# The first silu of a step and the scaling of the forward direction change places on ScalarE

**Profile.** How to read it: one execution, slowest core, us unless ns; L and a number is a source line. 1 busy time by engine, 2 the same in 40 slices (tenths; PEclk the granted TensorE clock), 3 DMA queues, 4 the chain that set the end, 5 groups by cost and what they waited for, 6 DMA issues and landing times. The chain is left out here.

```text
span 4238.8 us, 80009 instructions
## 1 busy us (share of the span) xinstructions
PE 3252.2 (77%) x22158; PEld 2134.8 (50%) x22158; DVE 3291.7 (78%) x7179; ACT 2602.0 (61%) x6579; POOL 2973.2 (70%) x3494
## 2 busy tenths in 40 slices
PE   8999988477777677777777557777878777777877
PEld 4666567366665566666666323333433333333333
DVE  4666631388888888888888758888888888888888
ACT  3555531477777777777777535556666555656665
POOL 1333320388888888888888847777877777777788
PEclk9999955555555555555555569999999999999999
DMA  4666540555555555555555232131323232223210
GB/s 180 203 204 203 152 120 16 122 149 148 148 149 146 149 148 147 151 145 150 147 148 148 95 114 102 63 109 65 113 68 111 69 111 69 104 68 111 68 38 34
DMA packets 708931, 507.20 MB, mean 120 GB/s; under 512 B 374118, under 2 KB 670503, under 8 KB 703272
## 3 DMA queue, kind: packets, MB, share of 16 engines
q1 hardware_dynamic: 708392, 501.11, 39.3%
HBM read 312.17 MB, written 188.77 MB: 118 GB/s over the span
## 5 line engine op out<-in xcount | busy, mean ns | idle before, releaser
L1482 ACT ACTIVATE part<-pair,gate 128x128 f32<-128x128 f32 x2304 | 655.7, 369 | 627.6 <-PE pair L1382 494.1
L864 PE MATMUL pair<-t_w,v_t 55*96 55x96 f32 x8192 | 850.7, 388 | 163.2 <-ACT sv L914 131.4
L864 PEld LDWEIGHTS pair<-t_w,v_t 55*96 55x96 f32 x8192 | 754.8, 268 | 255.5 <-ACT sv L914 160.9
L813 POOL TENSOR_TENSOR rstd<-var,mhalf 96x8 f32<-96x8 f32 x384 | 764.4, 1991 | 34.9 <-DVE var L987 19.1
L922 ACT ACTIVATE y_t<-y_t,rstd 96x128 f32<-96x128 f32 x1536 | 505.7, 405 | 344.2 <-POOL rstd L813 344.2
L1663 DVE SCALAR_TENSOR_TENSOR acc<-pair,gate,acc 128x128 f32<-128x128 f32 x1728 | 605.5, 350 | 61.9
L975 DVE TENSOR_TENSOR y_t<-sv,y_t 96x768 f32<-96x768 f32 x512 | 485.7, 966 | 171.4 <-ACT sv L914 158.0
L873 PE MATMUL bank<-ident,y_t 96*128 96x96 f32 x1536 | 350.9, 383 | 344.8 <-POOL y_t L822 327.4
L1534 POOL TENSOR_TENSOR part<-part 128x256 f32<-128x256 f32 x576 | 427.1, 742 | 197.8 <-ACT part L1482 194.4
L982 DVE BATCH_NORM_STATS2 stats<-y_t 96x6 f32<-96x256 f32 x1536 | 534.5, 406 | 0.0
L1382 PE MATMUL pair<-ew_hi,tok_hi 128*128 128x512 f16 x1152 | 460.2, 400 | 94.9 <-DVE acc L1663 83.0
(11 more groups left out here) (248 smaller groups left out, 6684.6 us busy)
## 6 DMA issues: line engine op xcount, KB each, us to landing
v_s<-v_tokens SPq DMA_DIRECT2D x768, 96.0 KB
u_s<-u_tokens SPq DMA_DIRECT2D x384, 192.0 KB, 2.6
xc<-in_x SPq DMA_DIRECT2D x32, 1152.0 KB, 6.4
v_tokens<-o_v SPq DMA_DIRECT2D x192, 192.0 KB, 2.1
u_tokens<-o_u SPq DMA_DIRECT2D x192, 192.0 KB, 2.4
z_cols<-zt SPq DMA_DIRECT2D x192, 192.0 KB, 2.8
z_rows<-zt SPq DMA_DIRECT2D x192, 192.0 KB, 2.7
zc<-z_cols SPq DMA_DIRECT2D x8, 4608.0 KB, 14.6
```

The source lines that it names most:

```text
L813: nc.gpsimd.tensor_tensor(rstd[0:LINE, n % 3, :, :], var[0:LINE, n % 3, :, :], mhalf[0:LINE, 0:1].unsqueeze(2).to_broadcast([LINE, CH, 2]) ...
L864: mm = nc.tensor.matmul(out[:, :, c, :], v_t[VR * r:VR * r + VK, k % 2, o, :, c], t_w[VR * r:VR * r + VK, o * CB + c, :].rearrange("p (m d ...
L1482: last = nc.scalar.activation(part[:, s % PR, e, :], pair[1][:, s % 2, e * C:(e + 1) * C], ACT.Copy, scale=gate[:, p, s, 4 + e:5 + e])
```

**Timings so far.**

| what | value |
|---|---|
| median of 3 runs | 4242.88 us (4237.71 to 4246.01) |
| the profiled execution | 4240.75 us |
| its span, first to last instruction | 4238.8 us |
| TensorE (PE) busy | 3252.2 us, 77% |
| VectorE (DVE) busy | 3291.7 us, 78% |
| ScalarE (ACT) busy | 2602.0 us, 61% |
| GpSimd (POOL) busy | 2973.2 us, 70% |
| mean granted TensorE clock | 0.742 of full speed |

**Reference program.**

```python
uv = x @ W_in.T + b_in
u, v = jnp.split(uv, 2, axis=-1)
u = jax.nn.silu(u)
v = depthwise_conv(v, dw_w, padding=3) + dw_b        # 7 taps along the sequence
v = jax.nn.silu(v)
y = u * v
mu, var = mean(y, axis=-1), mean((y - mu) ** 2, axis=-1)
y = (y - mu) * jax.lax.rsqrt(var + EPS) * gamma + beta
return y @ W_out.T + b_out
```

**Modification.** In steps with convolution, ScalarE's program calls `scale` behind the silu of the first of the step's two groups (`o` even); in the other steps it stays at the head.

```diff
                     for s in range(HCH):
-                        if s >= 1:
-                            scale(at, k, s - 1)
-                        elif not first:
-                            scale(at.then(-1), k - 1, HCH - 1)
+                        if s < FIRST:
+                            if s >= 1:
+                                scale(at, k, s - 1)
+                            elif not first:
+                                scale(at.then(-1), k - 1, HCH - 1)
                         for o in groups_of(s):
                             if ahead >= 1:
                                 conv_out(at.then(1), o)
                             if o % 2 == 0:
+                                scale(at, k, s - 1)
                                 z_out(at, s - ZOUT)
```

**Outcome.** Run time went down by 0.89%.

| what | value |
|---|---|
| median of 4 runs, changed kernel | 4205.77 us (4196.47 to 4206.18) |
| median of 4 runs, kernel before, beside it | 4240.94 us (4237.71 to 4246.01) |
| ratio, 95% interval | 0.9911 (0.9893 to 0.9928) |
| the profiled execution, its span | 4196.47 us, 4194.6 us |
| DVE, ACT, POOL busy | 3304.5, 2599.9, 3072.4 us |

The kernel became 35 us faster, 0.9%. ScalarE's busy time is nearly unchanged (2602.0 us before); GpSimd's rose by 99 us (2973.2 before), although its instructions are the same. Of this, 48 us are its layout copies (L806, 259.3 to 307.3 us) and 41 us its powers (L813, 764.4 to 805.0 us).

A forecast was written before the change was run, and what follows sets the result against it. ScalarE's order was taken to set the pace in every other step, then GpSimd's loop. 0.7 us plus two pairs at 0.5 to 0.6, about 1.75 us per half, over 31 halves gives 54 us: 4188 us, range 4150 to 4222.

The forecast's parts named there:

- The main cause of the gain: ScalarE's order paces every other step; with the silu first, a pair falls from 8.87 to about 8.25 us.
- The next bound: After the change GpSimd bounds the steps: its loop runs back to back in 4.12 us.
- The first step with convolution: VectorE idles 2.63 us there; the second product still waits for the second silu, so only about 0.7 us returns.
- the last two steps hold double layout copies on GpSimd and gain nothing: In the last two steps of a half, GpSimd holds double layout copies, so no gain was forecast there.
- The way to the other side: First silu waits for TensorE, delaying the scaling: 0.2 us in six steps, 37 us, 4280 us; slower at 0.06.

**Why the prediction came out as it did, and where it missed.**

The change moves ScalarE's first silu of a step ahead of the scaling of the forward direction, in the eight steps (of twelve in each half image) that also run a convolution. It made the kernel 0.9% faster: 4205.77 against 4240.94 us, ratio 0.9911 (0.9893 to 0.9928). The forecast was 4188 us in a range of 4150 to 4222; direction and range held, and a third of the forecast gain (54 us) was missing. With the new order in the first six of the eight steps alone the kernel became 59 us faster; with it in the last two alone, 20 us slower.

**The main cause of the gain was as forecast.** In every other step VectorE's product had waited about 0.33 us for a silu that stood behind the scaling, which itself waited for GpSimd's power. With the silu first, the wait is gone and a step takes about 4.12 us where it had alternated between 4.12 and about 4.74. With the new order in steps 4 to 9 alone, the first six of the eight, the kernel took 4183.55 us, 59 us less than the 4242.93 us measured beside it.

**The next bound had the right size.** The forecast put it at GpSimd's back-to-back loop of 4.12 us: the power (variances to -1/2) 2.29, the sum of the two directions, a layout copy, and the gaps between them. The changed kernel's powers start 4.12 us apart in most of these steps. But VectorE stands without idle time of note in such a step too, and 0.65 us of the 4.12 is the power's lengthening when it starts just behind VectorE's product (2.29 us, against 1.64 us when it starts ahead of it). So 4.12 us is the pace of two engines that hold each other up; which of them sets it was not tried.

**The first step with convolution was sized right.** The forecast gave it 0.7 us in a half, 22 us in all, since its second product still waits for the second silu. With the new order in that step alone the kernel took 4223.3 us, 20 us less; the second product still waits 2.03 us.

**The step that failed: "the last two steps hold double layout copies on GpSimd and gain nothing".** They lose. With the new order in these two steps alone the kernel took 4263.45 us, 20.5 us more than before. By giving these steps nothing, the forecast took it without a reason that GpSimd's work in them keeps its length. Before, the two copies took 1.16 us: VectorE's product, late behind its silu, started 0.2 us before they ended. With the product on time, the second copy of step 10 (in step 11 the first) starts together with it (1501.92 and 1501.91) and takes 1.41 us instead of about 0.6, and the two take 1.97 us. The second product, starting inside that copy, takes 1.36 us instead of 0.94. Steps 10 and 11 rise from 9.27 to 10.58 us; 0.46 us of that comes back in step 0 of the next half. That the overlap is the cause, and not the place of the scaling, was shown by keeping the new order and letting VectorE wait for the copies in these two steps: the copies took 1.16 us again and the time fell by 15 us, to 4190.28 us, although that kernel only has waits more. It also let the power start ahead of the product there (1.64 instead of 2.34 us). With the new order in steps 4 to 9 alone the power kept its 2.35 us and only the copies were short again, and steps 10 and 11 took 9.27 us as before: the loss goes with the copies.

The durations fit an exclusive claim: the copy takes one whole product (0.94 us) and then about 0.5 us more, near the 0.61 us that it takes beside the statistics. The Trainium skill, in "SBUF — State Buffer", section "Who interferes with whom", says that VectorE and GpSimd share a pair of SBUF ports as an exclusive lock, and that a VectorE instruction with two SBUF inputs contends with a GpSimd instruction that reads SBUF, while one with at most one SBUF input, outside the two-port modes, does not. SBUF is the on-chip memory that holds the tiles. The trace agrees in part. Beside the product, which reads `sv` and `y_t`, the copy took 1.41 us; when it started beside the statistics, which read `y_t` alone, it took 0.61 us. In steps 2 and 3, where it starts inside VectorE's scaling of `y_t` by `rstd`, another instruction with two inputs, it took 1.07 and 1.08 us. But VectorE's small instruction that writes `var` and reads `stats` alone took 0.43 us when it started inside a copy, until the copy ended, and 0.17 us beside a power; in which mode it ran, no run shows. And a product that started inside a power was not held up: where VectorE waited for the copies, the power started at 1501.53, the pair of products at 1501.69, and the pair took its usual 1.82 us. So a lock held for the length of every GpSimd instruction is not what these traces show. No run here varied where the product's inputs lie, so the mechanism rests on these durations and on the Trainium skill.

**The way to the other side did not happen.** The forecast's way to a slower kernel was that the silu, now first, waits for TensorE and holds the scaling back. The idle time ahead of the silus that TensorE ended fell in the profile from 52.7 to 10.1 us.

What stays open: the gains by step were read from medians of one trace each and agree with the times to some microseconds. That a part of what steps 10 and 11 lose or win turns up again in step 0 (0.46 of 1.31 us in the changed kernel, 0.72 of 1.17 us where VectorE waits) was read from the spacing of the powers, and not tried by itself.

**What to carry to other kernels.**

An instruction's duration in a trace holds for its neighbours of that moment; when a change lets one engine start earlier, look at what the engines beside it run at that moment, and price the overlap, not just the wait. A wait that looks like pure loss can be what keeps two engines apart; so apply a reordering step by step and keep it only where it pays. Here the new order in six of the eight steps was worth 59 us, and in all eight 35 us.

**What the runs showed of the hardware that was not expected.**

A GpSimd copy of 119x512 f32 took 0.61 us beside VectorE's statistics and 1.41 us when it started together with VectorE's product of two SBUF tiles; the product that started inside the copy took 1.36 instead of 0.94 us. GpSimd's power of 96x8 values took 2.28 to 2.41 us when it started while a product was running, and 1.64 to 1.66 us when it started ahead of one, in the traces of all six kernels; the product itself was not lengthened when the power was first. VectorE's `var` of 96x8 values took 0.43 us when it started inside a copy and 0.17 us beside a power. None of this appears as idle time: the blocked time lies inside the durations, and GpSimd's busy time rose by 99 us with the same instructions.
